# A decay mask brought ready-made by a skewed DMA, and a root moved inside a block inverse

## What was changed

The mask no longer comes from POOL. A row of `g_rows` now holds 128 values of G and behind them 128 times -1e30. A DMA from memory to memory copies, for j = 0 to 127, the 129 elements from place j on, one behind the other (`to_square`). Read back with 128 elements to a row, that sequence is a square matrix whose entry (j, i) is G_i for i >= j and -1e30 otherwise. A second DMA brings the square into `gr` (`log_decays`), and ACT takes the exponential of `gr` directly. The constant `never` becomes -1e30 everywhere. The sync engine now waits for ACT's `dec` of the item before (`a_dec`) where it waited for POOL's `gm`. On POOL the root stands inside the loop of the inverse, ahead of the thirteenth of its fourteen columns.

```diff
-        g_rows = nc.dram_tensor("g_rows", ((ITEMS + AHEAD + 1) * U, P), F32).ap()
+        g_rows = nc.dram_tensor("g_rows", ((ITEMS + AHEAD + 2) * U, 2 * P), F32).ap()
+        g_square = nc.dram_tensor("g_square", (2, U, P * (P + 1)), F32).ap()
...
-            def log_decays(m, ring):
-
-                sp.dma_start(gr[:, ring], g_rows[bass.ts(m, U)].rearrange("u i -> (u i)").unsqueeze(0).broadcast_to([P, U * P])).then_inc(rows_in, 16)
-
-            log_decays(0, 0)
+            def to_square(m, ring):
+
+                rows_m = g_rows[bass.ts(m, U)]
+                sp.dma_start(g_square[ring].rearrange("u (j d) -> u j d", j=P),
+                             bass.AP(rows_m.tensor, rows_m.offset, [[2 * P, U], [1, P], [1, P + 1]])).then_inc(squared, 16)
+
+            def log_decays(ring):
+
+                sp.dma_start(gr[:, ring], g_square[ring][:, 0:P * P].rearrange("u (j i) -> j u i", j=P)).then_inc(rows_in, 16)
+
+            to_square(0, 0)
+            to_square(1, 1)
+            sp.wait_ge(squared, 32)
+            log_decays(0)
...
-                wait(sp, g_gm, masked_m)
                 sp.wait_ge(rows_in, rows_m)
-                log_decays(t + AHEAD + 1, r % 2)
+                sp.wait_ge(squared, squared_m)
+                wait(sp, a_dec, decayed_m)
+                log_decays(r % 2)
+                to_square(t + AHEAD + 2, (r + 1) % 2)
...
-                act.wait_ge(g_gm, m1 + 1)
+                act.wait_ge(rows_in, 16 * (m1 + 1))
...
-                    nc.scalar.activation(dec[:, u], gm[:, u], ACT.Exp, bias=si[:, r1, 0, u:u + 1]).then_inc(a_dec, 1)
+                    nc.scalar.activation(dec[:, u], gr[:, (r + 1) % 2, P * u:P * (u + 1)], ACT.Exp, bias=si[:, r1, 0, u:u + 1]).then_inc(a_dec, 1)
...
-                pool.wait_ge(rows_in, 16 * (m1 + 1))
-                wait(pool, a_dec, 4 * m1)
-                wait(pool, a_on, m3 + 1)
-                nc.gpsimd.tensor_tensor(gm[:], gr[:, (r + 1) % 2].rearrange("p (u i) -> p u i", u=U), bc(never, 1, U),
-                                        ALU.add).then_inc(g_gm, 1)
...
+                        if steady and j == BLK - 3:
+                            pool.wait_ge(d_var, m3 + 1)
+                            nc.gpsimd.tensor_tensor(rstd[:], var[:], mhalf[:], ALU.pow).then_inc(g_rstd, 1)
...
-                if steady:
-                    pool.wait_ge(d_var, m3 + 1)
-                    nc.gpsimd.tensor_tensor(rstd[:], var[:], mhalf[:], ALU.pow).then_inc(g_rstd, 1)
```

More of the change, by code:

```diff
@@ L90, in build @@
         gr = sb("gr", [P, 2, U * P])
-        gm = sb("gm", [P, U, P])
         dec = sb("dec", [P, U, P])
@@ L134, in build @@
         in_x, in_w, in_c, in_wo = sem("in_x"), sem("in_w"), sem("in_c"), sem("in_wo")
-        in_acc, lanes_in, lanes_via, blocks_out, blocks_via, outs, rows_via, rows_in, zeroed = (
-            sem(n) for n in "in_acc lanes_in lanes_via blocks_out blocks_via outs rows_via rows_in zeroed".split())
+        in_acc, lanes_in, lanes_via, blocks_out, blocks_via, outs, rows_via, rows_in, squared, zeroed = (
+            sem(n) for n in "in_acc lanes_in lanes_via blocks_out blocks_via outs rows_via rows_in squared zeroed".split())
         (p_k, p_q, p_v0, p_v1, p_z, p_ks, p_qs, p_n, p_sq, p_x, p_w, p_xo, p_y, p_py,
@@ L148, in build @@
         d_tap = [sem(f"dve_tap_{n}") for n in ("k", "q", "v0", "v1")]
-        g_gm, g_blk, g_nkr, g_nk, g_rstd, g_step = (
-            sem("pool_" + n) for n in "gm blk nkr nk rstd step".split())
+        g_blk, g_nkr, g_nk, g_rstd, g_step = (
+            sem("pool_" + n) for n in "blk nkr nk rstd step".split())
         pre, pre_a, pre_d, pre_p = sem("pre"), sem("pre_act"), sem("pre_dve"), sem("pre_pe")
@@ L213, in _ @@
             sp.dma_start(acc[:, 0], xtok[:, NC - 1]).then_inc(in_acc, 16)
+            sp.wait_ge(in_c, 16 * 5)
+            sp.dma_start(g_rows[0:ITEMS * U, P:].rearrange("(c p) i -> p c i", p=P),
+                         never.unsqueeze(1).broadcast_to([P, ITEMS * U // P, P])).then_inc(rows_via, 16)
+            sp.dma_start(g_rows[ITEMS * U:, P:], never[0:(AHEAD + 2) * U]).then_inc(rows_via, 16)
             sp.wait_ge(pre_d, 17)
-            sp.dma_start(g_rows[0:ITEMS * U].rearrange("(c p) i -> p c i", p=P), grows).then_inc(rows_via, 16)
-            sp.dma_start(g_rows[ITEMS * U:], grows[0:(AHEAD + 1) * U, 0]).then_inc(rows_via, 16)
-            sp.wait_ge(rows_via, 32)
-            def log_decays(m, ring):
-                sp.dma_start(gr[:, ring], g_rows[bass.ts(m, U)].rearrange("u i -> (u i)").unsqueeze(0).broadcast_to([P, U * P])).then_inc(rows_in, 16)
-            log_decays(0, 0)
+            sp.dma_start(g_rows[0:ITEMS * U, 0:P].rearrange("(c p) i -> p c i", p=P), grows).then_inc(rows_via, 16)
+            sp.dma_start(g_rows[ITEMS * U:, 0:P], grows[0:(AHEAD + 2) * U, 0]).then_inc(rows_via, 16)
+            sp.wait_ge(rows_via, 64)
+            def to_square(m, ring):
[8 more added lines that the diff above has]
+            log_decays(0)
             registers = []
-            count_step = (4, 16, 1, 16 * NBLK, 16, 32, 1, 1, 16, 16 * NBLK)
+            count_step = (4, 16, 1, 16 * NBLK, 16, 32, 1, 4, 16, 16 * NBLK, 16)
             def count_at(t):
                 mb = t + 2
-                return (4 * (mb + 1), 16 * mb, mb, 16 * NBLK * (mb - 1), 16 * (mb + 1), 32 * mb, t + 1, t + AHEAD, 16 * (t + AHEAD + 1), 16 * NBLK * mb)
+                return (4 * (mb + 1), 16 * mb, mb, 16 * NBLK * (mb - 1), 16 * (mb + 1), 32 * mb, t + 1, 4 * (t + AHEAD), 16 * (t + AHEAD + 1),
+                        16 * NBLK * mb, 16 * (t + AHEAD + 2))
             def body(t, r, cx, loop):
@@ L237, in body @@
                     counts = count_at(t)
-                (mt_m, lanes_m, solved_m, placed_m, lanes_via_m, via_m, read_m, masked_m, rows_m, zeroed_m) = registers if steady else counts
+                (mt_m, lanes_m, solved_m, placed_m, lanes_via_m, via_m, read_m, decayed_m, rows_m, zeroed_m,
+                 squared_m) = registers if steady else counts
                 back = steady or mb > 0
-                wait(sp, g_gm, masked_m)
                 sp.wait_ge(rows_in, rows_m)
-                log_decays(t + AHEAD + 1, r % 2)
+                sp.wait_ge(squared, squared_m)
+                wait(sp, a_dec, decayed_m)
+                log_decays(r % 2)
+                to_square(t + AHEAD + 2, (r + 1) % 2)
                 if steady or mb >= 0:
@@ L286, in _ @@
             slots(sp, body)
+            sp.wait_ge(squared, 16 * (ITEMS + AHEAD + 2))
             sp.wait_ge(lanes_in, 16 * (ITEMS + AHEAD - 1))
@@ L766, in body @@
                     dve.wait_ge(pre_d, 19)
-                    dve.wait_ge(rows_via, 32)
+                    dve.wait_ge(rows_via, 64)
                 if do3:
@@ L997, in constants @@
     c[:, C_ONE:C_ONE + P] = 1
-    c[:, C_NEG:C_NEG + P] = np.where(i[:, None] > i[None, :], NEVER, 0.0)
+    c[:, C_NEG:C_NEG + P] = NEVER
     j = np.arange(BLK)
```

## The computation

```python
beta = jax.nn.sigmoid(b)
g = -jnp.exp(A_log) * jax.nn.softplus(a + dt_bias)
def step(state, inp):
    q_t, k_t, v_t, g_t, b_t = inp
    state = state * jnp.exp(g_t)[..., None, None]
    kv_mem = jnp.einsum('bhkv,bhk->bhv', state, k_t)
    delta = (v_t - kv_mem) * b_t[..., None]
    state = state + k_t[..., None] * delta[..., None, :]
    out = jnp.einsum('bhkv,bhk->bhv', state, q_t)
    return (state, out)
_, outs = lax.scan(step, state0, (qs, ks_, vs, gs, bs))
...
core_n = core * lax.rsqrt(var + EPS) * norm_w
core_n = core_n * jax.nn.silu(z)
```

## Baseline

| | |
|---|---|
| profiled execution | 2484.12 us, span 2482.2 us |
| TensorE matmul busy | 2381.9 us, 96% |
| VectorE busy | 2065.0 us, 83% |
| ScalarE (ACT) busy | 1831.5 us, 74% |
| GpSimd (POOL) busy | 1698.9 us, 68% |
| POOL's addition `gm` | 166.3 us, 131 times, 1270 ns each |
| POOL's inverse, the two lines of its loop | 554.6 + 474.9 us |
| queue of the sync engine | 401,992 packets, 103.76 MB, 19.1% of 16 engines' span |
| granted TensorE clock | 0.992 of full speed |

### One profiled run, no edit

One profiled execution on the slowest core, in us unless ns is written; L12 is line 12 of the kernel. 1 busy time (PEld: TensorE's weight loads), 2 busy tenths in 40 slices (PEclk: granted clock), 3 DMA queues, 4 the chain that ended last, 5 costly groups with the idle time before them and its releaser, 6 DMA issues.

```text
span 2482.2 us, 79972 instructions
## 1 busy us (share of the span) xinstructions
PE 2381.9 (96%) x23918; PEld 1949.9 (79%) x23918; DVE 2065.0 (83%) x5470; ACT 1831.5 (74%) x6234; POOL 1698.9 (68%) x4565
## 2 busy tenths in 40 slices
PE   4799999999999999999999999999999999999996
PEld 3678787887878888788887888888888888888885
DVE  3788888888888888888888888888888888888888
ACT  1577777777777777777777777777777777777772
POOL 0677677776767767677677776767767777677774
PEclk9899999999999999999999999999999999999998
DMA  3212222212222221221222122121212222221121
GB/s 132 45 38 56 42 52 45 49 40 45 52 45 49 48 50 40 45 49 46 52 44 54 36 47 51 44 54 40 57 37 44 54 41 56 41 52 41 40 57 36
DMA packets 406620, 120.91 MB, mean 49 GB/s; under 512 B 307064, under 2 KB 384712, under 8 KB 406344
## 3 DMA queue, kind: packets, MB, share of 16 engines
q1 hardware_dynamic: 401992, 103.76, 19.1%
q10 hardware_dynamic: 4608, 16.91, 2.3%
HBM read 71.35 MB, written 44.90 MB: 47 GB/s over the span
## 4 chain that ended last, share of the span: by engine, by line
PE 74%; POOL 8%; ACT 6%; DMA 4%; issue 3%; DVE 3%; POOLq 1%; SPq 0%; ACTq 0%; DVEq 0%
PE bank L338 16%; PE bank L332 13%; PE bank L424 9%; PE bank L344 7%; PE bank L497 7%; PE bank L467 4%; POOL prod L953 3%; PE bank L357 3%; POOL tl L957 3%; PE bank L401 3%; PE bank L416 3%; PE bank L489 3%; PE bank L389 3%; DMA m_rows<-mp 2%; ACT ys L572 2%
## 5 line engine op out<-in xcount | busy, mean ns | idle before, releaser
L957 POOL TENSOR_TENSOR tl<-tl,prod 32x14 f32<-32x14 f32 (+6 forms) x1820 | 554.6, 305 | 142.6
L953 POOL TENSOR_TENSOR prod<-lanes,tl 32x14 f32<-32x14 f32 (+6 forms) x1820 | 474.9, 261 | 142.5
L338 PE MATMUL bank<-xw,wh 128*128 (+1 forms) x2096 | 529.8, 394 | 21.2 <-ACT os L650 15.4
L338 PEld LDWEIGHTS bank<-xw,wh 128*128 128x128 f32 x2096 | 380.3, 190 | 104.4 <-issue 37.4
L753 DVE SCALAR_TENSOR_TENSOR cv<-bank,wh,cv 128x256 f32<-128x256 f32 x786 | 343.7, 480 | 136.1 <-ACT cv L567 134.9
L753 DVE SCALAR_TENSOR_TENSOR ckq<-bank,wh,ckq 128x256 f32<-128x256 f32 x786 | 367.6, 481 | 24.6 <-ACT ckq L567 11.7
L943 POOL TENSOR_TENSOR tl<-lanes,cst 32x256 f32<-32x256 f32 x130 | 109.0, 839 | 302.4 <-DMA lanes<-m_rows 302.4
L650 ACT ACTIVATE os<-os,rstd 128x128 f32<-128x128 f32 x512 | 163.6, 390 | 175.6 <-POOL rstd L966 175.6
L424 PE MATMUL bank<-xw,wh 128*128 (+1 forms) x1048 | 262.4, 392 | 16.4 <-DVE ckq L753 7.1
L344 PE MATMUL bank<-state,kq 128*128 128x256 f32 x1024 | 263.5, 380 | 0.0
L497 PE MATMUL bank<-wo,og 128*128 128x256 f32 x1032 | 245.7, 381 | 0.9 <-DVE og L837 0.9
(11 more groups left out here) (135 smaller groups left out, 5607.7 us busy)
## 6 DMA issues: line engine op xcount, KB each, us to landing
gr<-g_rows SPq DMA_DIRECT2D x132, 256.0 KB, 3.3
m_rows<-mp SPq DMA_DIRECT2D x130, 256.0 KB, 2.3
mp<-cst SPq DMA_DIRECT2D x1040, 4.0 KB, 1.8
tu<-from_lanes SPq DMA_DIRECT2D x1032, 8.0 KB, 1.7
wh<-wall ACTq DMA_DIRECT2D x16, 776.0 KB, 4.4
from_lanes<-tl SPq DMA_DIRECT2D x258, 32.0 KB
lanes<-m_rows SPq DMA_DIRECT2D x130, 32.0 KB, 1.9
wo<-wout ACTq DMA_DIRECT2D x16, 256.0 KB, 3.0
```

The lines of the kernel that those rows point to most:

```text
L338: last = nc.tensor.matmul(bank(g, NB, WIN), w[:, n, k, :], xw[:, cx, k, :, :], start=k == 0, stop=k == KT - 1)
L953: nc.gpsimd.tensor_tensor(part, bc(lanes[:, j, j + 1:], 2, j), bc(tl[:, 0, j, 0:j], 1, n), ALU.mult).then_inc(g_step, 1)
L957: nc.gpsimd.tensor_tensor(tl[:, 0, j + 1:, 0:j], tl[:, 0, j + 1:, 0:j], part, ALU.subtract).then_inc(g_step, 1)
```

## Forecast, written ahead of the run

TensorE was taken to work in nearly all of an item's 18.1 us. Delay less slack, 1.2 - 0.65 = 0.55 us on 128 items, adds 70 us, less some 12 us: about 2540 us, range 2464 to 2690.

## On the chip

Run time went up by 16.3%.

The changed kernel takes 2886.79 us (median of 4 runs, 2878.89 to 2904.60), against 2483.35 us (4 runs) before. The ratio is 1.1634, with a 95% interval of 1.1579 to 1.1688: slower by about 403 us. The profiled execution has a span of 2877.0 us.

What follows compares the result with a forecast made beforehand.

Steps and rivals of the forecast that it cites:

- The path: Loop within one item: store of mp, from_lanes, tu, TensorE, next product, next store; a late store lengthens every item.
- 0.65 us of slack: Between the tu transfers landing at 1222.3 and TensorE needing tu at 1222.94; a delay up to this costs nothing.
- The delay, 1.2 us by estimate: On the sync queue, load and copy ahead of the store put it back 1.2 us, their start-ups overlapping.
- The bound of that delay, 3.8 us: Largest store delay on the sync queue, transfers wholly one behind the other: 3.3 + 2.3 - 1.8 = 3.8 us.
- Which of the two transfers: Mask load and skewed copy, some 520 KB together, stand in the sync queue 1.8 us ahead of the store.
- The root, 12 us won back: POOL's root comes about 2 us earlier, so TensorE waits less for ACT's scaling: some 12 us gained.
- The 15.4 us: TensorE's total wait, 17 times, where the query projection waits for ACT's scaling, which waits for POOL's root.
- POOL's addition: Removed from POOL; TensorE cannot gain directly from a shorter POOL, and the solve does not start sooner.

## Afterwards

### Why the prediction was right in its way and wrong in its size

The forecast was slower, 2540 us with a range of 2464 to 2690; measured were 2886.79 us, against 2483.35 before.

The main cause is the skewed memory-to-memory copy ahead of the store of `mp`. Its outermost dimension is four, and it keeps only about a quarter of the DMA engines busy: for 3 us, after the load and most of the store had passed, their share stood at 0.25 to 0.29. The store and the `from_lanes` transfers issued behind it are late by that: the store landed after 6.1 us instead of 2.3. With the copy moved behind the `tu` transfers and nothing else changed the kernel took 2463.66 us, and with the copy left where it was but laid out over all engines 2555.13 us.

- **The path.** The prediction said that the store of `mp`, `from_lanes`, `tu` and TensorE's next product close a loop within one item, with some 0.65 us of slack. This held. After the change TensorE's weight loads wait for `tu` in each of 128 items, 385.9 us in all; with the copy out of the way it is 7.2 us. The slack was not measured by itself, but it fits: with the copy spread over all engines the first `tu` came 4.84 us after the store's issue in the median, 1.50 us later than before, and (1.50 - 0.65) us x 128 = 109 us, where that kernel was 98 us slower than the one with the root alone moved.
- **The delay, 1.2 us by estimate.** This is the step that failed. The forecast let the load and the copy put the store back by 1.2 us. After the change the first `tu` came 6.85 us after the store's issue instead of 3.34 in the items compared, 3.5 us late, and 6.79 instead of 3.34 in the median of all. The 1.2 us had no working of its own, and no row priced the copy: the durations used were those of the load, 3.3 us, and of the store, 2.3 us. That the copy has four outermost, which the diff shows, did not enter. Spread over all engines, the copy brought a delay of 1.50 us, near the estimate, and a kernel of 2555.13 us: the estimate fits a copy that uses all engines, which this one does not.
- **The bound of that delay, 3.8 us.** The forecast put 3.3 + 2.3 - 1.8 = 3.8 us for transfers wholly one behind the other. The 2.3 us is the store's own time; taken so, the sum is the store's landing behind the load, a delay of 1.5 us, and it has no term for the copy. Only with 2.3 us as a price for the copy is 3.8 us a delay. That the store did land 3.8 us later (6.1 - 2.3) is luck: the delay came not from two transfers at full rate in turn but from one that ran on a quarter of the engines. And by the forecast's own sum, a delay of 3.8 us is worth (3.8 - 0.65) us x 128 = 403 us, which its range, up to 2690 us, left out.
- **Which of the two transfers.** The prediction feared the load and the copy alike. The load costs nothing that shows: with the copy left out and the load in place the kernel took 2458.37 us, in one run, and the store landed after 2.3 us, as before.
- **The root, 12 us won back.** It was undersized. The root's move alone, on the kernel before, brought 2457.60 us, 29 us less than before. The 15.4 us that the forecast read are only TensorE's idle time, in one item of each head. Those items were longer by about 1.25 us, 20 us in all; some 5 us more lie in the other items of the loop, and the last 4 us are not located.
- **POOL's addition.** The forecast said that a shorter POOL brings nothing directly. No run speaks against it: with the addition gone, the copy left out and the root moved the kernel took 2458.37 us, in one run, against 2457.60 us with the addition kept and the root moved.
- **The clock was not foreseen.** TensorE's matmuls were busy for 2451.1 us after and 2382.4 us with the copy spread, at mean granted clocks of 0.963 and 0.993. From store to store in the trace after, behind the first four items, 80 items at full clock took 20.59 us in the mean, and 45 with a lower clock 22.42 us; 1.49 us of the difference is TensorE's longer busy time, 67 us over the 45 items.

The sum of the terms as measured: (3.51 - 0.65) us x 128 = 366 us for the delay, less 29 us for the root, is 337 us of the 403. The delay is that of one item; with the medians of all items the sum is 8 us smaller. What is left over is of the size of the 67 us of the slower clock, but no run isolates them.

### What to carry to other kernels

Before a transfer is put ahead of one that something waits for, look at how its outermost dimension spreads it, not at its bytes alone: 258 KB per item with four outermost cost 332 us more here than the same 258 KB with 128 outermost. In a queue issued in program order, a transfer that nobody waits for soon belongs behind the ones on the path; there even the slow form cost little: the kernel took 2463.66 us with it, and 2458.37 us, in one run, without any copy. When a change has two parts, time each alone: here one part won 29 us and was buried by the other.

### What the runs showed of the hardware that was not expected

The sync engine's own issue of the store took longer behind the copy on four engines, 1230 ns in the median against 397 before. Behind the same copy spread over all engines the row is (count, shortest, median and longest ns, first and last start):

```profile
L266 SPq DMA_DIRECT2D m_rows<-mp x130: 371/379/627, 68.2 to 2497.4; - x130
```

So in this kernel the copy on few engines also held up the engine that issues; with the copy spread the median was 379 ns.

TensorE's granted clock fell after some of its waits for `tu`, and not after others. Two stretches of the kernel after, in two items that follow each other (stretch and length; busy us and instruction count of TensorE's matmuls, its weight loads, VectorE, ACT and POOL; granted clock, DMA share, GB/s):

```profile
1126.00:1131.00 5.00, 4.62 (x88) 4.25 (x91) 1.59 (x4) 3.38 (x14) 3.93 (x13) 1.00 0.07 6
...
1149.00:1152.00 3.00, 3.00 (x32) 2.88 (x26) 0.44 (x1) 1.91 (x5) 2.36 (x9) 0.51 0.08 7
```

In the first item TensorE had waited 2.30 us for `tu`, and the clock stayed at 1.00, that is 2.4 GHz. In the second it had waited 2.91 us, and from about a microsecond into the next work the clock was 0.51, that is 1.2 GHz, for about 3.5 us. The same eight matmuls on `ys` and `mp` took 2.07 us there and 1.16 us in the first item. The length of the wait alone does not decide it: elsewhere in the same trace the clock fell after a wait of 1.99 us (work from 277.77 us on) and stayed at 1.00 after one of 3.13 us (work from 1894.07 us on). Item by item, from store to store in the same columns, the price shows:

```profile
1114.71:1135.13 20.42, 17.99 (x186) 14.80 (x185) 15.43 (x42) 13.98 (x49) 11.64 (x35) 1.00 0.21 47
1135.13:1157.54 22.41, 19.43 (x186) 16.27 (x185) 15.55 (x42) 14.30 (x49) 11.87 (x35) 0.92 0.20 46
```

The item with the lower clock is 2.0 us longer: the wait is 0.6 us longer, and TensorE is busy 1.4 us longer for the same work. A delay of TensorE thus cost more in some items than its own length.
